# Mixture of experts with a rotation: one-expert blocks, full and half, in place of masked segments

## What was changed

The pairs are laid out so that no block holds two experts. An expert gets whole blocks of 128 rows, and what is left gets a full block or one or two half blocks of 64 rows; there are 14 full and 7 half blocks, two halves of different experts forming one paired unit (three of these, and one with a single half). The routed units are 18 in place of 21, the weights loaded for them 21 as before. Layer 1 of a paired unit runs eight matmuls of 64 columns; layer 2 takes the weights as the stationary side, so its output is transposed, copied and transposed back. The mask and the sum over segments go; the rotation reads the output of layer 2 directly. New VectorE operations choose which expert's rest becomes a full block. The transposes of h and the placing come ahead of the first dense unit, and one dense unit moves from the front to the back (three and five).

```diff
-NB = TOPK * NTS
-SEG = NB + E - 1
-SEGP = 24
-HEAD = 4
-UNITS = SEG + E
+FULL = TOPK * NTS
+HALVES = E - 1
+PAIRED = (HALVES + 1) // 2
+NB = FULL + PAIRED
+FETCH = FULL + HALVES
+HP = P // 2
+HEAD = 3
+UNITS = NB + E
...
+        def is_paired(u):
+            return HEAD + FULL <= u < HEAD + NB
+        def fetches(u):
+            if is_dense(u):
+                return []
+            if not is_paired(u):
+                return [u - HEAD]
+            first = FULL + 2 * (u - HEAD - FULL)
+            return [i for i in (first, first + 1) if i < FETCH]
+        def parts(u):
+            if is_dense(u):
+                return [(dw[expert_of(u)], 0, P)]
+            if not is_paired(u):
+                return [(w[(u - HEAD) % WBUF], 0, P)]
+            return [(w[i % WBUF], n * HP, (n + 1) * HP) for n, i in enumerate(fetches(u))]
+        def rows_of(b):
+            return HP if b == NB - 1 and HALVES % 2 else P
...
-            for i in range(SEG):
+            for i in range(FETCH):
...
-                nc.scalar.activation(chunk(hid[u % 3], c), chunk(ps_hid[u % 3], c), ACT.Relu,
-                                     bias=weights(u)[:, B1_AT + c:B1_AT + c + 1]).then_inc(relu_done, 1)
+                for weights, lo, hi in parts(u):
+                    ins = nc.scalar.activation(hid[u % 3][:, c * P + lo:c * P + hi], ps_hid[u % 3][:, c * P + lo:c * P + hi], ACT.Relu,
+                                               bias=weights[:, B1_AT + c:B1_AT + c + 1])
+                ins.then_inc(relu_done, 1)
...
+            dve.wait_ge(pe_counts, 1)
+            link(nc.vector.tensor_scalar(whole_key[:], ps_counts, FLOOR, ROUND, ALU.subtract, ALU.add))
+            nc.vector.scalar_tensor_tensor(minus_rest[:], whole_key[:], ROUND, ps_counts, ALU.subtract, ALU.subtract).then_inc(counts_read, 1)
+            dve.wait_ge(counts_read, 1)
+            larger_step = mark(nc.vector.tensor_tensor(larger[:], minus_rest[:].unsqueeze(1).to_broadcast([P, E, E]),
+                                                       minus_rest[:].unsqueeze(2).to_broadcast([P, E, E]), ALU.is_lt))
+            second_step = mark(nc.vector.tensor_scalar(second_half[:], minus_rest[:], -(HP + 0.5) / P, None, ALU.is_lt))
+            mark(nc.vector.tensor_reduce(minus_k[:], minus_rest[:], AXIS.X, ALU.add))
+            marked(larger_step)
+            rank_step = mark(nc.vector.tensor_reduce(rank[:], larger[:], AXIS.X, ALU.add))
+            marked(second_step)
+            halves_step = mark(nc.vector.scalar_tensor_tensor(rest_halves[:], minus_rest[:], -0.5 / P, second_half[:], ALU.is_lt, ALU.add))
+            marked(rank_step)
+            link(nc.vector.tensor_scalar(rest_full[:], rank[:], minus_k[:, 0:1], -0.5, ALU.add, ALU.is_lt))
+            full_step = mark(nc.vector.scalar_tensor_tensor(n_full[:], whole_key[:], ROUND, rest_full[:], ALU.subtract, ALU.add))
+            marked(halves_step)
+            half_step = mark(nc.vector.scalar_tensor_tensor(n_half[:], rest_full[:], 0.5, rest_halves[:], ALU.is_lt, ALU.mult))
+            marked(full_step)
+            full_step = mark(nc.vector.tensor_tensor_scan(end_full[:], n_full[:], n_full[:], 0.0, ALU.add, ALU.bypass))
+            marked(half_step)
+            half_step = mark(nc.vector.tensor_tensor_scan(end_half[:], n_half[:], n_half[:], 2.0 * FULL, ALU.add, ALU.bypass))
+            def by_tile(a):
+                return a.unsqueeze(1).to_broadcast([P, NTS, E])
+            place = ps_place.rearrange("p (t e) -> p t e", t=NTS)
             dve.wait_ge(pe_place, 1)
-            link(nc.vector.tensor_tensor(placed[:], picked[:, :, 1:], ps_place.rearrange("p (t e) -> p t e", t=NTS).unsqueeze(1).to_broadcast([P, TOPK, NTS, E]),
-                                         ALU.mult))
+            over_step = mark(nc.vector.tensor_tensor(over[:], place, by_tile(n_full[:]), ALU.is_ge))
+            marked(full_step)
+            full_step = mark(nc.vector.tensor_tensor(start_full[:], end_full[:], n_full[:], ALU.subtract))
+            marked(half_step)
+            half_step = mark(nc.vector.tensor_tensor(start_half[:], end_half[:], n_half[:], ALU.subtract))
+            marked(full_step)
+            nc.vector.tensor_tensor(full_at[:], place, by_tile(start_full[:]), ALU.add).then_inc(place_read, 1)
+            marked(half_step)
+            link(nc.vector.scalar_tensor_tensor(to_half[:], start_half[:], 0.5, end_full[:], ALU.mult, ALU.subtract))
+            marked(over_step)
+            link(nc.vector.tensor_tensor(moved[:], over[:], by_tile(to_half[:]), ALU.mult))
+            dve.wait_ge(place_read, 1)
+            link(nc.vector.tensor_tensor(place_at[:], full_at[:], moved[:], ALU.add))
+            link(nc.vector.tensor_tensor(placed[:], picked[:, :, 1:], place_at[:].unsqueeze(1).to_broadcast([P, TOPK, NTS, E]), ALU.mult))
...
+            for lo, hi, ends in ((0, FULL, end_full), (FULL, FETCH, end_half)):
+                step = mark(nc.vector.tensor_tensor(past[:, lo:hi], tab[0:1, BLOCK_NO + lo:BLOCK_NO + hi].unsqueeze(2).to_broadcast([1, hi - lo, E - 1]),
+                                                    ends[0:1, 0:E - 1].unsqueeze(1).to_broadcast([1, hi - lo, E - 1]), ALU.is_ge))
+            marked(step)
+            with nc.allow_low_precision("whole numbers up to 7"):
+                nc.vector.tensor_reduce(owner_i[:], past[:], AXIS.X, ALU.add).then_inc(owner_done, 1)
...
+            dve.wait_ge(token_done, 1)
+            link(nc.vector.scalar_tensor_tensor(unused_at[:], token_at[:], 0.0, tab[:, UNUSED_AT:UNUSED_AT + NB], ALU.is_equal, ALU.mult))
+            link(nc.vector.tensor_tensor(base_at[:], unused_at[:], token_at[:], ALU.add))
...
             def rotate_y(b):
-                rotate(y_rot[:, b, :], y_turn[:, b % 2, :], y_all[:, b * D:(b + 1) * D], factors[:, b, :]).then_inc(y_turned, 1)
+                u, n = HEAD + b, rows_of(b)
+                if is_paired(u):
+                    q = b - FULL
+                    dve.wait_ge(l2_done, u + 1)
+                    nc.vector.tensor_copy(yt[:, q, 0:n], ps_yt[q % 2][:, 0:n]).then_inc(yt_copied, 1)
+                    dve.wait_ge(y_back, q + 1)
+                else:
+                    dve.wait_ge(l2_done, u + 1)
+                dve.wait_ge(y_read, u)
+                rotate(y_rot[0:n, b, :], y_turn[0:n, b % 2, :], ps_y[u % 2][0:n, :], factors[0:n, b, :]).then_inc(y_read, 1)
...
-                nc.vector.scalar_tensor_tensor(y_all[:, at], ps_y[u % 2], mine[:, i:i + 1], y_all[:, at], ALU.mult, ALU.add).then_inc(y_added, 1)
...
-                for c in range(C):
-                    ins = nc.tensor.matmul(chunk(ps_hid[u % 3], c), chunk(weights(u), c), moving, start=True, stop=True)
+                for weights, lo, hi in parts(u):
+                    for c in range(C):
+                        ins = nc.tensor.matmul(ps_hid[u % 3][:, c * P + lo:c * P + hi], chunk(weights, c), moving[:, lo:hi], start=True, stop=True)
...
+                if is_paired(u):
+                    q = u - HEAD - FULL
+                    if q == 0:
+                        pe.wait_ge(b2_added, 2)
+                    elif q == 1:
+                        pe.wait_ge(xt_copied, NB)
+                    else:
+                        pe.wait_ge(yt_copied, q - 1)
+                    pe.wait_ge(relu_done, C * (u + 1))
+                    for weights, lo, hi in parts(u):
+                        for c in range(C):
+                            ins = nc.tensor.matmul(ps_yt[q % 2][:, lo:hi], weights[:, FF + c * D:FF + (c + 1) * D],
+                                                   hid[u % 3][:, c * P + lo:c * P + hi], start=c == 0, stop=c == C - 1)
+                else:
+                    if u == 0:
+                        pe.wait_ge(counts_read, 1)
+                    if u >= 2:
+                        pe.wait_ge(y_read, u - 1)
+                    (weights, _, _), = parts(u)
+                    for c in range(C):
+                        pe.wait_ge(relu_done, C * u + c + 1)
+                        ins = nc.tensor.matmul(ps_y[u % 2], chunk(hid[u % 3], c), weights[:, FF + c * D:FF + (c + 1) * D], start=c == 0, stop=c == C - 1)
                 ins.then_inc(l2_done, 1)
+            def transpose_y(u):
+                q, n = u - HEAD - FULL, rows_of(u - HEAD)
+                pe.wait_ge(yt_copied, q + 1)
+                pe.wait_ge(y_read, u - 1)
+                nc.tensor.transpose(ps_y[u % 2][0:n, :], yt[:, q, 0:n], ident).then_inc(y_back, 1)
...
-            layer1(0)
             h_transposes(0)
+            h_transposes(1)
             pe.wait_ge(half_in, 16)
-            pe.wait_ge(picked_done, 1)
-            for k in range(TOPK):
-                nc.tensor.matmul(ps_place.rearrange("p (t e) -> p t e", e=E), half_c[:, BEFORE:BEFORE + P], picked[:, k, 1:, :],
-                                 start=k == 0, stop=False)
-            for t in range(NTS - 1):
```

(110 more changed lines are left out.)

130 lines of the change are left out of this document (32 added, 98 removed).

## The program it belongs to

```python
h = (x - mu) * rsqrt(var + 1e-05) * ln_g + ln_b              # x: 4 x 256 x 128 floats
h = (h - m_t) * rsqrt(v_t + 1e-08) * gamma + beta            # over the 256 positions; gamma, beta from a small subject network
h_flat = h.reshape(-1, D)                                    # 1024 tokens, D = 128
gates, idx = top_k(softmax(h_flat @ router_w), 2)            # 8 experts
gates = gates / gates.sum(-1, keepdims=True)
hid = relu(einsum('nd,edf->nef', h_flat, exp_w1) + exp_b1)   # 512 hidden units for each expert
eout = einsum('nef,efd->ned', hid, exp_w2) + exp_b2
y = einsum('ned,ne->nd', eout, combine)                      # combine: the two gates of a token
out = rotate(x + y, theta, phi)                              # pairs of features, angles for each of 4 sequences
```

## The kernel as it stood

| what | value |
|---|---|
| time, median of 3 (lowest, highest) | 92.59 us (90.8, 93.76) |
| profiled execution: time, span | 91.3 us, 89.4 us |
| TensorE busy | 75.7 us, 85% of the span |
| VectorE, ScalarE, GpSimd busy | 57.0, 41.0, 41.0 us |
| chain that ended last | TensorE 59%, DMA 20%, VectorE 9% |
| one matmul instruction, mean: layer 1, layer 2 of segments | 277, 275 ns |
| granted TensorE clock, slice 15.6 to 17.9 us, next slice, mean of the run | 0.8, 0.5, 0.959 |
| expert weights loaded for segments | 21 x 514.0 KB |
| VectorE between the segments' layers: one rotation of a block | 0.36 + 0.48 us |

### Profiler output for the unedited kernel

One profiled execution on the slowest core, in us unless ns is written; L12 is line 12 of the kernel. 1 busy time (PEld: TensorE's weight loads), 2 busy tenths in 40 slices (PEclk: granted clock), 3 DMA queues, 4 the chain that ended last, 5 costly groups with the idle time before them and its releaser, 6 DMA issues.

```text
span 89.4 us, 2216 instructions
## 1 busy us (share of the span) xinstructions
PE 75.7 (85%) x606; PEld 68.6 (77%) x606; DVE 57.0 (64%) x254; ACT 41.0 (46%) x141; POOL 41.0 (46%) x81
## 2 busy tenths in 40 slices
PE   4966994999996949999999997999999999998000
PEld 1325841999995929999999996999999999997000
DVE  0389298865996365173656779575677667767591
ACT  0524544025685005761665554567756775671000
POOL 7317677740047787777400004444664466440330
PEclk9999999858999999999999999999999999999965
DMA  0947999998507889999998988879981100112934
GB/s 13 301 87 250 318 365 343 246 408 341 190 6 252 265 270 285 338 388 408 406 381 287 311 287 296 283 230 278 302 261 70 59 33 29 37 59 28 356 124 138
DMA packets 8939, 20.85 MB, mean 233 GB/s; under 512 B 1440, under 2 KB 4576, under 8 KB 8928
## 3 DMA queue, kind: packets, MB, share of 16 engines
q1 hardware_dynamic: 6640, 17.79, 59.1%
q0 software_dynamic: 896, 1.84, 5.6%
q10 hardware_dynamic: 1392, 1.09, 4.3%
HBM read 18.75 MB, written 1.97 MB: 232 GB/s over the span
## 4 chain that ended last, share of the span: by engine, by line
PE 59%; DMA 20%; DVE 9%; issue 3%; ACT 3%; POOL 1%; SPq 1%; ACTq 0%; DVEq 0%
PE bank L933 27%; PE bank L941 23%; DMA xg<-h_rows,token_at 5%; DMA x_tok<-in_x 5%; DMA y_tok<-y_rows 4%; DMA h_rows<-h_tok 4%; DMA y_rows<-y_rot,pair_at 3%; PE bank L887 2%; PE bank L880 2%; PE bank L907 2%; DVE out_tok L851 2%; PE bank L874 1%; DVE out_tok L850 1%; DVE feat_part L576 1%; POOL xg L398 1%
## 5 line engine op out<-in xcount | busy, mean ns | idle before, releaser
L478 ACT ACTIVATE hid<-bank,w 128x128 f32<-128x128 f32 x84 | 23.8, 369 | 21.1 <-PE bank L933 21.1
L406 POOL DMA_INDIRECT y_rows<-y_rot,pair_at x14 | 13.6, 971 | 22.6 <-DVE y_rot L763 22.6
L933 PE MATMUL bank<-xt,w 128*128 x168 | 22.4, 277 | 1.5 <-DVE xt L743 1.5
L941 PE MATMUL bank<-w,hid 128*128 128x128 f32 x168 | 22.2, 275 | 0.0
L933 PEld LDWEIGHTS bank<-xt,w 128*128 128x128 f32 x168 | 20.3, 192 | 2.0 <-issue 1.9
L941 PEld LDWEIGHTS bank<-w,hid 128*128 128x128 f32 x168 | 20.4, 192 | 0.0
L398 POOL DMA_INDIRECT xg<-h_rows,token_at x14 | 13.7, 977 | 9.5 <-DMA h_rows<-h_tok 5.5
L797 DVE SCALAR_TENSOR_TENSOR y_all<-bank,mine,y_all 128x128 f32 x21 | 7.4, 350 | 11.2 <-PE bank L941 11.0
L478 ACT ACTIVATE hid<-bank,dw 128x128 f32<-128x128 f32 x32 | 8.9, 378 | 3.7 <-PE bank L933 3.7
L933 PE MATMUL bank<-scaled,dw 128*128 128x128 f32 x64 | 9.3, 295 | 0.0
L941 PE MATMUL bank<-dw,hid 128*128 128x128 f32 x64 | 8.3, 278 | 0.5 <-DVE dense L777 0.5
(11 more groups left out here) (161 smaller groups left out, 83.4 us busy)
## 6 DMA issues: line engine op xcount, KB each, us to landing
w<-in_experts SPq DMA_DIRECT2D x21, 514.0 KB, 4.7
dw<-in_experts SPq DMA_DIRECT2D x8, 514.0 KB, 8.4
x_tok<-in_x SPq DMA_DIRECT2D x2, 256.0 KB, 3.6
y_tok<-y_rows SPq DMA_DIRECT2D x2, 256.0 KB, 3.6
half_c<-in_halves SPq DMA_DIRECT2D x1, 448.0 KB, 9.0
b2r<-in_b_rows SPq DMA_DIRECT2D x1, 256.0 KB, 9.4
h_rows<-h_tok SPq DMA_DIRECT2D x2, 128.0 KB, 2.1
h_rows<-h_tok ACTq DMA_DIRECT2D x2, 128.0 KB, 3.0
```

Source lines behind the costliest of these rows:

```text
L406: nc.gpsimd.indirect_dma_start(out=y_rows[:, :], out_offset=bass.IndirectOffsetOnAxis(ap=pair_at[:, b:b + 1], axis=0), in_=y_rot[:, b, :], ...
L478: nc.scalar.activation(chunk(hid[u % 3], c), chunk(ps_hid[u % 3], c), ACT.Relu, bias=weights(u)[:, B1_AT + c:B1_AT + c + 1]).then_inc(relu ...
L933: ins = nc.tensor.matmul(chunk(ps_hid[u % 3], c), chunk(weights(u), c), moving, start=True, stop=True)
L941: ins = nc.tensor.matmul(ps_y[u % 2], chunk(hid[u % 3], c), weights(u)[:, FF + c * D:FF + (c + 1) * D], start=c == 0, stop=c == C - 1)
```

## Measured

Change in run time: +3.0%.

The kernel became slower: ratio 1.0298 (95% interval 1.019 to 1.0407), median 95.0 us against 93.18 us. The interval lies clear of 1, but not of a slowdown of 2%. The profiled execution took 94.45 us, its span 92.6 us, against 91.3 and 89.4 us before. Ratios leave out disturbed executions, where too few are left no interval is given, and the profiles of the four experiments with idle matmuls and of the one that moves the placing in the kernel before are of such executions.

The account below looks back on a forecast made before the run. TensorE was taken as the bound from 33 to 82 us; half blocks counted about zero, and 1.1 + 0.9 + 1.8 + 0.3 less 0.9 gave 3.2 us more, so 95.8 us, between 90.5 and 98.5 us.

Parts of the forecast that it names:

- half blocks save no TensorE time: TensorE, routed units: float32 weight changes set the pace, so 14 full plus 7 halves cost like 21 units; about zero.
- the later token list: Front: VectorE operations before the placing's product delay the list to near 26.8 us, the first gather by about 1.1 us.
- 20 small VectorE operations: Before the placing's product: 0.17 us each, some 3.3 us, less about 1 us for the earlier placing.
- h in memory no longer binds: Front, before the first gather: h reaches memory earlier and stops being the limit; no separate size given.
- the additions among the blocks: TensorE's four more transposes in and four back, about 0.9 us, and VectorE's rotations, perhaps 0.3 us.
- Eight transposes: TensorE, among the blocks: four more transposes in and four back, about 0.9 us added.
- VectorE's hold-up: Blocks where x is rotated too: VectorE's rotations may cost 0.3 us more.
- the dense unit behind: TensorE: one dense unit moved behind the gathers adds 1.8 us, less 0.9 us of slack at the end.
- 0.9 us of slack: At the end: the dense sum had 0.86 us before the loads; the fifth dense unit uses it up.
- half columns lower the granted clock: TensorE's half blocks: the clock might fall, as to 0.5 after the logits, making the kernel slower still; no separate chance.
- The forecast's rival, columns as the pace: TensorE: seven halves give back 6.3 us, kernel 89.3 us; no own chance, faster by over 2% had 0.2.

## Review

### Why the prediction was right

The forecast was 3.2 us more, 95.8 us; measured were 95.0 us against 93.18 us (medians), a ratio of 1.0298.

**The main cause, and a step that was right: half blocks save no TensorE time.** The forecast read from the router's logits, 0.13 us an instruction at 8 columns, that a float32 matmul is paced by its change of weights, so that 14 full and 7 half blocks cost like 21 units. In the changed kernel 16 instructions of 64 columns take 1.73 us, 0.108 each, and 8 of 128 columns 0.89 us, 0.112 each. With all 128 columns run in the two-half units the 16 took 1.79 us, and the stretch of paired units 18.12 us against 18.15 us. So three units fewer bring almost nothing, and what was added to lay out such blocks is loss: with the moved dense unit put back in front, the new layout and placing alone still took a ratio of 1.0268. In the profiled pair the change loses 2.39 us between the logits and the fourth routed unit and 2.05 us from there to the end. Whether the pace is set by the change of float32 weights or by a fixed time for each float32 instruction, no run tells apart; for float32 half blocks it comes to the same. Float16 matmuls were faster: 14 with weights of 128 columns each took 0.96 us at the upper level, 0.07 us each. The Trainium skill says on the page "TensorE: Matmul & The Clock Gate", section "LDWEIGHTS (loading the stationary operand)", that a weight load's time goes by the number of the weights' columns; its formula gives an estimate of 107 ns at 128 columns. The trace agrees in so far as a float32 instruction takes 0.108 us at the upper clock level; at the lower level it takes 0.216 us (8 in 1.73 us), float16 takes less, and no run changed the number of the weights' columns.

**Right: the later token list.** The forecast put 20 small VectorE operations on the path, 3.3 us, and the first gather 1.1 us later. The new operations took 2.7 us; counted from the logits the token list came 1.53 us later (10.32 us against 8.79 us) and the gather 0.94 us later. That the gather came out so well is in part luck: the forecast had the list at about 26.8 us, 11.2 us after the logits, which is 0.9 us too late, and left out the 0.87 us between the list and the gather. Seven other profiles agree: 8.80 and 8.81 us in two variants of the old kernel that keep its placing, 10.28 to 10.53 us in five of the changed one whose logits weren't slowed; but in two of these five the last to hold the list up was not VectorE but the dense layers ahead of its matmuls, 24 instructions in 5.47 us at a clock of 0.50. The second block, which gates further weights' loads, was transposed 1.58 us later; the gather took 5.0 us to land in place of 4.39 us. Loading the weights without waiting for the gathers, with TensorE's wait filled, only moved the delay: the third block's gather took 7.33 us, ratio 1.0413 (1.0264 to 1.0562). That the two share the memory traffic fits this, but is argued. What the later list costs by itself is less than the whole 2.39 us: in the old kernel, with the placing moved ahead of the dense work, the list came at 10.43 us too, and in that profile the fourth unit began 0.89 us later than before (23.40 us against 22.51 us), with no measurable change of the time (0.9944).

**Right: h in memory no longer binds.** GpSimd's wait before the first gather ended with the store of h before, and with the token list after.

**Right in kind: the additions among the blocks.** Eight transposes at 0.11 us were forecast, and they are there. VectorE's hold-up was forecast at 0.3 us and is 0.7 us: with the rotations of x moved to later blocks, the layers went from 0.96 to 1.14 us back to 0.89 us and the stretch got 0.72 us shorter. Missed were a dense layer of 0.95 us that now stands ahead of the last block's transpose, and 0.5 us where the first layer 2 of a paired unit begins (it and the layer 1 ahead of it took 1.93 and 1.97 us in place of 1.73 us). These four, 3.05 us, less 0.35 us for the slightly faster half columns and less about 0.8 us for a stall that the old kernel had near 55 us and the new one hasn't, give about 1.9 of the 2.29 us by which the stretch from the fourth unit to the last block grew.

**Mis-sized: the dense unit behind.** The forecast gave it 1.8 us less 0.9 us of slack, with TensorE as the bound to 82 us; in the profile before, the chain of waits leaves TensorE at 78.4 us, for the scatter and the loads of y. With four units in front again the changed kernel took a ratio of 1.0268 in place of 1.0298, which is no difference: the path of y had itself become longer, so the unit hides behind it (the loads of y ended at 87.4 us there, the fifth unit's dense sum and its rotation at 88.5 us in the changed kernel). In the old kernel, three in front and the waits filled, the unit's move cost nothing measurable (1.0014). The costs don't add up: the moved unit alone, in the old kernel, took a ratio of 1.026, the new layout and placing alone 1.0268, both together 1.0298.

**Missed: the clock after the wait.** The forecast feared that half columns lower the granted clock; they ran at 1.00. It fell to the lower level elsewhere, after TensorE had waited 1.93 and 1.03 us for the first gathered blocks, and stayed at 0.50 until 36.3 us. What that can cost, the old kernel shows: with three dense units in front and nothing else it took a ratio of 1.026, with 11 matmul instructions from 34 to 36 us at a clock of 0.50; with idle matmuls in the waits besides it took 1.0014, with 19 instructions there at 0.99. The Trainium skill warns of this on the same page, section "HAM oscillation — how this bites in real kernels": waits for DMA between bursts let the clock fall, and the next burst starts slow; the trace agrees (0.50), and here after waits of 1.93 and 1.03 us, shorter than those of the kernel on the page. For the changed kernel it isn't settled. In one profile with the waits filled and the clock at 1.00 TensorE waited 0.80 us ahead of the fourth unit; from the second block's transpose to that unit it took 5.84 us in place of 7.04 us. These executions scattered too much for a verdict on time.

So the sum, 3.2 us, came near the 2.98% measured partly by luck, with two errors against each other: the clock was missed, and the dense unit was put too high. The 3.2 us between the two profiled spans are luck too: counted from the logits the profiles differ by 4.44 us, and 1.24 us of this were hidden because x arrived earlier. The forecast's rival, columns as the pace, was given 89.3 us; by its own numbers, 92.59 + 3.2 - 6.3, it is 89.5 us. Open is how the 0.8 us from the second block's transpose to the fourth unit, 7.04 against 6.23 us, divides between the clock and the loads behind the gathers: with one out of the way the other took its place in that profile. That this wait of 0.80 us, and one of 0.85 us at the same place with four units in front and the wait filled, are for weights is an inference from the order of the loads; no row names them.

### What to carry to other kernels

Before splitting a matmul into smaller pieces, find a row with few columns in the same profile: if it runs at the pace of the wide ones, pieces with their own weights save next to nothing (3% here, in float32), and what they need in sorting, transposes and copies is pure cost. Work moved out of a wait isn't free even when the wait stays as long: the matmuls after an empty wait can run at half the clock, so look at the granted clock behind every gap, and fill it with idle matmuls as a test. And where gathers and loads run together, hurrying one can delay the other: here a gather took 7.33 us with the loads issued ahead of it. What an earlier index list would have been worth, no run shows.

### What the hardware showed that was not expected

A small difference in waiting went with a change of the clock. With four dense units in front, the changed kernel's TensorE waited 1.19 us ahead of the second block, with almost no wait before the first, and the granted clock was 0.50 from 34 to 36 us; the kernel before waited 0.32 and 0.98 us at the same place and kept 1.00. The lower level also showed earlier in the front, at places that differed from one execution to the next: the 16 logits instructions took 1.92 to 3.56 us, and three dense first layers, 24 instructions, 3.3 us in one profile and 5.47 us in another. The row of the granted clock is not always enough to see this: in the profile with 3.56 us for the logits it shows 1.00 there, so the pace of the instructions has to be read beside it.

The kernel before varied too. Of 33 executions of it, six had a mean granted clock of 0.96 and spans of 88.7 to 89.5 us, and eighteen one of 0.89 to 0.91 and spans of 89.5 to 92.4 us. The profile before (0.959) is one of the first kind, and the changed kernel's four executions lay at 0.89 to 0.92, so part of the 3.2 us between the two profiles may be this and not the change.
